# Rotary attention: wider operand transfers, shift rows moved within SBUF, blanks set during the layernorm, per-batch work spread over the loop

**Profile.** How to read it: one execution, slowest core, us unless ns; L and a number is a source line. 1 busy time by engine, 2 the same in 40 slices (tenths; PEclk the granted TensorE clock), 3 DMA queues, 4 the chain that set the end, 5 groups by cost and what they waited for, 6 DMA issues and landing times. The chain is left out here.

```text
span 2974.0 us, 63073 instructions
## 1 busy us (share of the span) xinstructions
PE 2355.0 (79%) x25313; PEld 1614.2 (54%) x25365; DVE 2155.7 (72%) x3993; ACT 1552.5 (52%) x3983; POOL 261.3 (9%) x279
## 2 busy tenths in 40 slices
PE   6777777777777777779948999999878757777677
PEld 5676676666666666654415666666323222222376
DVE  6999999999999999961036777787267656664365
ACT  3556555656665566543245777776411134555344
POOL 0000000000000000000021010100024301110422
PEclk9878888888888888879978999999989978999788
DMA  5111011111111110101039999995100011110421
GB/s 177 31 30 31 23 25 30 31 31 30 30 31 31 31 31 18 29 24 45 0 105 229 247 231 242 234 235 133 36 0 0 0 48 47 41 40 13 172 59 63
DMA packets 200042, 214.37 MB, mean 72 GB/s; under 512 B 32150, under 2 KB 185766, under 8 KB 194310
## 3 DMA queue, kind: packets, MB, share of 16 engines
q1 hardware_dynamic: 197353, 205.39, 26.3%
q0 software_dynamic: 2400, 4.95, 0.5%
HBM read 138.16 MB, written 74.74 MB: 72 GB/s over the span
## 5 line engine op out<-in xcount | busy, mean ns | idle before, releaser
L1387 DVE TENSOR_REDUCE ra_top<-ps 128x1 f32<-128x512 f32 x256 | 161.2, 684 | 96.4 <-PE ps L1191 90.8
L2718 DVE TENSOR_REDUCE dl_ZO<-dl_XP 128x64 f32<-128x128 f32 (+6 forms) x448 | 219.8, 491 | 15.4
L2714 DVE TENSOR_TENSOR dl_XP<-dl_ZO,dl_G 128x64 f32<-128x64 f32 (+6 forms) x448 | 194.7, 435 | 15.4
L1899 ACT ACTIVATE da_AB<-ps 128x384 f32<-128x384 f32 x256 | 124.7, 491 | 141.6 <-PE ps L1760 137.7
L1308 ACT ACTIVATE ra_PT<-ps 128x512 f32<-128x512 f32 x256 | 136.7, 597 | 117.5 <-PE ps L1210 116.7
L2052 DVE TENSOR_TENSOR ps<-ps,da_window 128x192 f32<-128x192 f32 (+1 forms) x256 | 101.3, 396 | 117.5 <-PE ps L1783 113.2
L1909 ACT ACTIVATE da_E<-ps,da_top 128x512 f32<-128x512 f32 x256 | 176.2, 688 | 17.3 <-DVE da_top L2055 16.9
L2055 DVE TENSOR_REDUCE da_top<-ps 128x1 f32<-128x512 f32 x256 | 177.0, 692 | 8.8
L1790 PE MATMUL ps<-ident,da_E 128*128 128x128 f32 x1024 | 168.3, 287 | 1.3 <-ACT da_E L1909 1.3
L2289 PE MATMUL ps<-X,dl_taps_q 128*128 128x128 f32 x1088 | 148.5, 304 | 0.0
L2289 PEld LDWEIGHTS ps<-X,dl_taps_q 128*128 128x128 f32 x1088 | 145.3, 220 | 1.8
(11 more groups left out here) (402 smaller groups left out, 5749.4 us busy)
## 6 DMA issues: line engine op xcount, KB each, us to landing
da_bands<-da_AB SPq DMA_DIRECT2D x128, 384.0 KB, 3.8
dl_Abc<-dl_ends SPq DMA_DIRECT2D x64, 512.0 KB, 6.1
da_window<-da_bands SPq DMA_DIRECT2D x128, 192.0 KB, 4.4
da_across<-da_bands SPq DMA_DIRECT2D x128, 192.0 KB, 4.5
da_parts<-da_split SPq DMA_DIRECT2D x64, 96.0 KB, 3.4
rf_We<-in_rf_We SPq DMA_DIRECT2D x1, 4608.0 KB, 23.1
da_K<-da_parts SPq DMA_DIRECT2D x16, 256.0 KB
da_Q<-da_parts SPq DMA_DIRECT2D x16, 256.0 KB
```

The source lines that it names most:

```text
L1387: eng.tensor_reduce(top[:, m % 2, u:u + 1], ps[:, score_bank(UNITS * m + u), :], AXX, ALU.max, negate=True).then_inc(s["maxima"], 1)
L1899: eng.activation(AB[:, j % STAGES, h, :, :], ps[:, band_bank(v), 0:2 * BAND].rearrange("p (k x) -> p k x", k=2), ACT.Copy)\
L2714: link(eng.tensor_tensor(XP[:, :, :, SB - t:], seen.unsqueeze(1).to_broadcast([P, 2, I, t + 1]), G[:, x:x + 2, keys][:, ::-1, :].unsqueeze ...
L2718: link(eng.tensor_reduce(ZO[:, to:to + 1 + (2 * I - 1) * CH:CH].rearrange("p (k i) -> p k i", k=2), XP[:, :, :, SB - 1 - t:], AXX, ALU.add))
```

**Old kernel.**

| what | us |
| --- | --- |
| time, median of 3 runs (2952.15 to 2956.07) | 2954.67 |
| span of the profiled execution | 2974.0 |
| first projection of rotary attention starts | 2416.63 |
| first score tile (L1191) starts | 2444.37 |
| first transposed tile (L1210) starts | 2467.39 |
| last exponential starts | 2737.92 |
| last instruction of the part (L1398) starts | 2749.38 |
| next layernorm's first product starts | 2750.38 |

**Computes.**

```python
def _L3_attn_ref(x, wq, wk, wv):
    xq = (x @ wq.T).reshape(B, S, N_HEAD, HEAD_DIM).astype(jnp.float32)
    xk = (x @ wk.T).reshape(B, S, N_HEAD, HEAD_DIM).astype(jnp.float32)
    xv = (x @ wv.T).reshape(B, S, N_HEAD, HEAD_DIM).astype(jnp.float32)
    cos, sin = _rope_cos_sin(S, HEAD_DIM)
    q = _apply_rope(xq, cos, sin)
    k = _apply_rope(xk, cos, sin)
    scores = jnp.einsum('bqhd,bkhd->bhqk', q, k) / jnp.sqrt(jnp.asarray(HEAD_DIM, dtype=q.dtype))
    attn = jax.nn.softmax(scores, axis=-1)
    out = jnp.einsum('bhqk,bkhd->bqhd', attn, xv)
    return out.reshape(B, S, N_HEAD * HEAD_DIM)

x = _layernorm(x + _L3_attn_ref(x, L3_attn_wq, L3_attn_wk, L3_attn_wv), axis=-1)
```

**Modification.**

- The replication moves from the read to the write: queries are written as 8 slots (parts 0,0,0,1,1,1,2,2), keys as 8 slots (0,1,2,0,1,2,0,1), in three transfers each. A group is then read by one transfer of 64 rows for each operand, after one of zeros.
- The rows of maxima go from SBUF to SBUF, in three transfers, with no DRAM buffer between.
- The constant rows of QS, KS and the blanks of V are set during the layernorm ahead, by GpSimd and VectorE.
- The first two batches are projected at the start (banks 0 to 7); VectorE does the adds and subtractions of the first batch's split, GpSimd those of the second.
- In the loop the division of the batch before goes over the first two groups (the reciprocal in four pieces), the value product to the second group, projections and splits of the batch after next to the last two groups and the next batch's first. The transpose of the maxima comes at unit 3 instead of 1. The last batch's placing is begun in the last iteration.

```diff
@@ -1063,13 +1063,15 @@
     LEAD = 2
     DEPTH = P
     COPIED = 4
+    PIECES = 4
+    DIVIDED = PIECES + 1
...
+    SLOTS = ROWS // DH
+    parts = [c.nc.dram_tensor(f"ra_parts{i}", (SIDES, SLOTS, P, T), BF16, kind="Internal").ap() for i in range(2)]
...
+        packed_ones = 1.0019378662109375
+
+        def packed_rows(tile):
...
+        def rotary_pool_blanks(eng):
+            eng.memset(packed_rows(KS), packed_ones).then_inc(s["ones"], 1)
+            eng.wait_ge(s["ones"], 1)
+            own = V[:, :, :, :, :].rearrange("p e k g (h c) -> p (e k) g h c", c=32)
+            for i in range(2):
+                eng.memset(own[:, :, i::2, :, 16 * i:16 * i + 16], 1.0)
+                eng.memset(own[:, :, i::2, :, 16 - 16 * i:32 - 16 * i], 0.0)
+
+        def rotary_vector_blanks(eng):
+            eng.memset(packed_rows(QS), 0.0)
+            eng.memset(zero[:, :].bitcast(F32), 0.0)
+
+        c.pool_blanks, c.vector_blanks = rotary_pool_blanks, rotary_vector_blanks
...
-        PACKING = ((QS, 0, 0, 0, 3, 1), (KS, 1, 0, 0, 2, 3), (QS, 0, 3, 1, 3, 1), (KS, 1, 6, 0, 1, 2), (QS, 0, 6, 2, 2, 1))
-        PACKS = len(PACKING) + 1
+        REPEATED = ((0, 0, 3), (1, 3, 3), (2, 6, 2))
+        CYCLED = ((0, 3), (3, 3), (6, 2))
+        WRITES = len(REPEATED) + len(CYCLED)
+        PACKS = 3
...
         def project_bank(b, i):
-            return SIDE_BANK if b else i
+            return NPROJ * b + i if b < 2 else SIDE_BANK
+
+        def token_bank(b):
+            return SIDE_BANK if b else 3
...
-            def write(b):
-                for j in range(SIDES):
-                    eng.wait_ge(s["split"], b * SIDES + j + 1)
-                    eng.dma_start(parts[b % 2][j].rearrange("a p t -> p a t"), split[:, j, :, :]).then_inc(s["written"], 16)
+            def write_queries(b):
+                eng.wait_ge(s["split"], b * SIDES + 1)
+                for part, first, times in REPEATED:
+                    eng.dma_start(parts[b % 2][0, first:first + times].rearrange("i p t -> p i t"),
+                                  split[:, 0, part, :].unsqueeze(1).to_broadcast([P, times, T])).then_inc(s["written"], 16)
+
+            def write_keys(b):
+                eng.wait_ge(s["split"], b * SIDES + 2)
+                for first, count in CYCLED:
+                    eng.dma_start(parts[b % 2][1, first:first + count].rearrange("i p t -> p i t"),
+                                  split[:, 1, 0:count, :]).then_inc(s["written"], 16)
 
             def pack(m):
                 b, g = m // GROUPS, m % GROUPS
-                eng.wait_ge(s["written"], 16 * SIDES * (b + 1))
                 if b:
                     eng.wait_ge(s["tscores"], UNITS * (m - GROUPS + 1))
-
...
                 eng.dma_start(QS[ROWS:ROWS + PARTS, g, :, :].rearrange("p h t -> p (h t)"), zero[:, :]).then_inc(s[f"packed{m % 3}"], 16)
+                eng.wait_ge(s["written"], 16 * WRITES * (b + 1))
+                for tile, side in ((QS, 0), (KS, 1)):
+                    buf = parts[b % 2][side, 0]
+                    src = bass.AP(buf.tensor, buf.offset + g * QUAD * T, [[HEADS * T, ROWS], [1, QUAD * T]])
+                    eng.dma_start(tile[0:ROWS, g, :, :].rearrange("p h t -> p (h t)"), src).then_inc(s[f"packed{m % 3}"], 16)
...
             def shift_rows(m):
-                g, buf = m % GROUPS, notes[m % 2]
...
                 eng.wait_ge(s["parted"], m + 1)
-                eng.dma_start(buf, shifts[:, :, :]).then_inc(s["noted"], 16)
-                eng.wait_ge(s["noted"], 16 * (m + 1))
...
-
-            write(0)
-            eng.wait_ge(s["ones"], 1)
-            pack(0)
-            eng.wait_ge(s["scores"], 1)
-            for m in range(1, LEAD + 1):
+                for part in range(PARTS):
+                    dst = QS[ROWS + part:ROWS + part + 1, g, :, :].rearrange("p h (t q) -> p (h t) q", t=QT)
+                    eng.dma_start(dst, shifts[:, part, :]).then_inc(s["shifts"], 16)
+
+            write_queries(0)
+            write_keys(0)
+            for m in range(LEAD + 1):
                 pack(m)
+            write_queries(1)
+            write_keys(1)
             shift_rows(0)
...
@@ -1155,27 +1184,26 @@
                     pack(m + LEAD + 1)
                 if m + 1 < NITER:
                     shift_rows(m + 1)
-                if g == 0 and b + 1 < B:
-                    write(b + 1)
+                if g == 0 and b and b + 1 < B:
+                    write_queries(b + 1)
+                    write_keys(b + 1)
...
         @block.tensor
         def _(eng):
             def project(b, i):
-                if b:
+                if b >= 2:
                     eng.wait_ge(s["multiplied"], b * NPROJ + i)
-                if b and i == 0:
-                    eng.wait_ge(s["kept"], GROUPS * (b - 1) + 2)
-                if b >= 2 and i == 0:
-                    eng.wait_ge(s["divided"], 2 * (b - 1))
...
             def token_values(b):
                 if b:
-                    eng.wait_ge(s["multiplied"], NPROJ * (b + 1))
-                bank = SIDE_BANK if b else 4
+                    eng.wait_ge(s["divided"], divided(b - 1))
+                else:
+                    eng.wait_ge(s["multiplied"], NPROJ)
+                bank = token_bank(b)
...
-            def turn(m, values, divided):
+            def turn(m):
+                b, g = m // GROUPS, m % GROUPS
...
+            def put(b, den, bank, halves):
+                for i in halves:
+                    mm = eng.matmul(ps[:, bank, :], place[:, den, i, :], OS[:, i, :], start=i == 0, stop=i == 1)
+                if 1 in halves:
+                    mm.then_inc(s["placed"], 1)
 
             eng.wait_ge(s["loaded"], 16)
-            for i in range(NPROJ):
-                project(0, i)
+            for b in range(2):
+                for i in range(NPROJ):
+                    project(b, i)
             token_values(0)
-            eng.wait_ge(s["ones"], 6)
             for U in range(UNITS):
                 matrix(U)
-            turn(0, 1, 0)
...
@@ -1257,36 +1292,46 @@
                         transposed(n + 2)
                     if n and v % QUAD == 0:
                         mix((n - 1) // UNITS, (n // QUAD - 1) % QT)
-                    if v == 1 and m + 1 < NITER:
-                        turn(m + 1, min((m - 1) // GROUPS + 2, B) if m else 1, (m - 1) // GROUPS if m else 0)
-                    if g == 0 and b and v in (4, 6):
-                        put(b - 1, int(v == 4))
-                    if g == 0 and b + 1 < B:
-                        if 8 <= v < 8 + NPROJ:
-                            project(b + 1, v - 8)
-                        if v == 13:
-                            token_values(b + 1)
+                    if v == 3 and m + 1 < NITER:
+                        turn(m + 1)
+                    if g == 0 and b and v == 6:
+                        eng.wait_ge(s["kept"], m + 2)
+                        eng.wait_ge(s["taken"], 2 * b)
+                        put(b - 1, 1, SIDE_BANK, (0, 1))
+                    if g == 1 and b and v == 6:
+                        eng.wait_ge(s["kept"], m + 2)
+                        put(b - 1, 0, SIDE_BANK, (0, 1))
+                    if g == 1 and b + 1 < B and v == 12:
+                        eng.wait_ge(s["kept"], m + 2)
+                        token_values(b + 1)
+                    if g >= 2 and b + 2 < B and v in (6, 10):
+                        eng.wait_ge(s["kept"], m + 2)
+                        project(b + 2, 2 * (g - 2) + (v == 10))
+                    if m == NITER - 1 and v in (8, 10):
+                        eng.wait_ge(s["taken"], 2 * B - 1)
+                        put(B - 1, int(v == 8), int(v == 10), (0,))
             mix(NITER - 1, QT - 1)
-            put(B - 1, 1)
-            put(B - 1, 0)
+            eng.wait_ge(s["taken"], 2 * B)
+            put(B - 1, 1, 0, (1,))
+            put(B - 1, 0, 1, (1,))
...
-            high(0, 0)
-            high(0, 1)
-            middle(0, 0)
-            middle(0, 1)
-            eng.wait_ge(s["ones"], 4)
+            for j in range(SIDES):
+                high(0, j)
+                middle(0, j)
             values(0)
+            for j in range(SIDES):
+                high(1, j)
+                middle(1, j)
             keep(0)
             for m in range(NITER):
                 b, g = m // GROUPS, m % GROUPS
@@ -1326,34 +1372,30 @@
                     exponential(m, v)
                     if v == 2 and g % 2 == 0 and m:
                         take((m - 1) // GROUPS, (g // 2 + 1) % 2)
-                    if v == 3 and m + 1 < NITER:
+                    if v == 5 and m + 1 < NITER:
                         keep(m + 1)
-                    if g == 0 and b + 1 < B:
-                        if v == 12:
-                            high(b + 1, 0)
-                        if v == 14:
-                            high(b + 1, 1)
-                            values(b + 1)
-                        if v == 15:
```

(154 more changed lines are left out.)

33 lines of the change are left out of this document (14 added, 19 removed).

**Estimate beforehand.** TensorE was taken to set the pace, with waits around each batch's first iteration; gains of 60 and 6 in the loop, 5 at the start and 3 at the end sum to 74, less 2 gives 72: 2883 us, range 2862 to 2908.

**Effect.** The kernel now needs 2.7% less time.

The changed kernel takes 2876.84 us (median of 4 runs, 2876.09 to 2881.28) beside 2955.37 us of the kernel before: 78.5 us less, ratio 0.9734 with a 95% interval of 0.9719 to 0.9749. The forecast was 2883 us.

A forecast was written before the change was run, and what follows sets the result against it.

The forecast's parts named there:

- The loop: Score tiles of all batches: waits in and after each batch's first iteration shrink, period 74.9 to 53 to 55 us.
- three batch changes: Passage from one batch to the next in the loop: 20 us less in each of three, 60 in all.
- the tail: End of the scores: the last division no longer holds it up, some 6 us more gained.
- the excess of VectorE: In the loop, VectorE's 7.5 us a batch exceed its slack a little where the reciprocal pieces bunch.
- Rows of maxima behind the packs: At batch changes, their transfer queued behind the next batch's packs; TensorE waited and VectorE sat idle 7.60 us at 2584.13.
- The start: Before the loop: blanks leave the path, second pack waits no longer, writes of 2 MB eat half; 5 us gained.
- The end: After the last scores: placing half done before the 3.36 us reciprocal, second placing no longer follows it; 3 us gained.
- Late packs: Deduction from the summed gain for packs that come late: 2 us, leaving 72 us.
- The rival of the prediction: Wider writes ahead of maxima rows hold TensorE at start and after writes, ending near 2965 us; 0.03 slower by over 0.2%.

**Why the prediction was right.**

The forecast was 2883 us, 72 less than before, with a range of 2862 to 2908. Measured were 2876.84 us, 78.5 less and inside the range. "The part" below is rotary attention in the trace, from its first projection to the end of its last sum; it became 79.4 us shorter (333.4 to 254.0).

**The loop, forecast 60 us for three batch changes and 6 for the tail: measured 65.5.** The reading was that TensorE sets the pace, and that it waits once a batch: reciprocal and projections take turns through one bank of PSUM, and the rows of maxima stand behind the next batch's packs (the reads of its operands). It was right, and is the main cause of the outcome: with this work put back into the first iteration of each batch, and all transfers and blanks as changed, the kernel took 2933.13 us, and 54.1 of the 79.4 us in the part were lost again.

The sizes inside it were off, and in part cancelled by luck. All 30 us between 45 us of undisturbed tiles and the period of 74.9 us were taken for waits; TensorE was idle for only 16.9 us of it, and the rest was its own side work and tiles at a low clock behind the waits (mean clock 0.93). What stays was put at some 4 us of TensorE's projections, value products and placings, which with a period of 53 to 55 us leaves 4 to 6 us for the excess of VectorE. Measured in the new kernel, the side work was 4.1 + 1.2 + 3.8 = 9.0 us a batch, more than double, and the excess of VectorE 0.9 us, the only wait of TensorE for maxima in a batch. The new period came out at 54.9 us with projections, and 51.5 without, because the two errors nearly cancel.

Nor was the gain even. The first batch gave 15.6 us, the next two 20.0 and 26.5, the tail 3.5. The third period was 78.0 us before, with waits of 8.2 and 2.3 us for tiles on VectorE; and after, it holds no projections, since those of the second batch are made at the start, those of the third and fourth in the first two periods. This move of four projections out of the loop is worth some 3.4 us (54.9 less 51.5), and was not in the forecast.

**Rows of maxima behind the packs.** Right in the mechanism. With the once-a-batch work put back, and wide packs and the direct path in SBUF kept, the rows were ready at 2479.86 (us from the span's start) and issued at 2485.95, 6.1 us later, and TensorE waited 4.10 us. In the kernel before, the issue came 4.9 us late, and the rows' write to DRAM then took 7.4 us while narrow packs were under way. The direct path has no share in the gain of the changed kernel: with the rows over DRAM again the part took 254.1 us against 254.0. In the changed kernel the next batch's parts are written in time: in the second batch the issues of the writes end at 2516.30 and the pack is issued at 2519.20, and the rows, ready at 2523.76, are issued at 2523.78.

**The start, forecast 5 us: measured 10.1.** This term of the sum was mis-sized. It is made of three pieces.

- Up to the issue of the first pack, 16.3 us became 16.0. With the old narrow writes, and the blanks moved, it was 14.1: the blanks gave 2.2 us, and the 2 MB of writes took back 1.9. The forecast let the writes eat half of a gain of some 10.
- The first scores followed the first pack's issue after 5.0 us and no longer after 11.4: 6.3 us, which were not priced at all.
- From the first scores to the first transposed tile, 23.0 us became 19.5: the second pack no longer waits for the first scores, as the prediction said; there TensorE had been idle for 2.56 us.

The blanks, too, are worth more than the memset of 3.47 us ahead of the multiplies, by which they were priced: with them put back the start took 11.2 us more, since a memset of 6.88 us further down ended 0.07 us before the first score tile. In the kernel before it ended at 2442.14, 2.2 us before the packs were in, and so was hidden; with packs this fast it would have been the limit.

**The end, forecast 3 us: measured 3.7.** Right: the second placing no longer stands behind the reciprocal (2.92 us before).

**Late packs, forecast to cost 2 us: nothing.** No row of maxima kept a matmul of the changed loop waiting. The rival of the prediction, in which the wider writes hold TensorE up by 25 us at the start and by 20 after each write, did not show: there is no such wait, and the start became shorter.

The separate prices do not add up to 79.4: the spreading of the once-a-batch work 54.1, blanks 10.3, old transfers 8.0, each put back alone, 72.4 together. The other 7 belong to the changes jointly. Under the old schedule transfers and blanks together save 25.3 us in the part (333.4 to 308.1), and 17.8 of these in the loop (270.5 to 252.7), where they shorten stalls that the new schedule does not have; put back one by one under the new schedule they cost 18.3, 16.4 of it at the start, where together they gave only 6.6 under the old one.

**What to carry to other kernels.**

In a software pipeline, work that comes once a batch should be laid out by the slack of each unit and not where it becomes possible: here four projections cost 2 us each in consecutive units through one bank (8 us a batch), and 0.9 us each at least four units apart (3.4 us a batch). Where one engine issues all transfers in program order, a wait for late data stands in front of everything behind it; look at what is queued ahead of a late transfer before its path is changed (the direct path for the rows of maxima was worth 0.1 us here). Constants belong in the idle time of the stage before: with them put back at the start, the part took 10.3 us more.

**What the runs showed of the hardware.**

- A memset of 3 rows by 8192 bf16 took 6.88 us on VectorE; one of 64 rows by 4096 32-bit words took 3.47 us there and 3.51 us on GpSimd, and one of 128 rows by 4096 again 3.47 us on VectorE. The number of rows did not matter, the elements of a row did.
- Two transfers of 64 rows (256 KB each) landed 5.0 us after the first issue, where five of 24, 48, 24, 16 and 16 rows (512 KB in all) and one of zeros took 11.4, 4.1 of them for the issues. The rows were of 4 KB in both; the busy share over all 16 DMA engines was one to two tenths in the slow case, and mostly seven to nine tenths in the fast one.
- The reciprocal of 128x512 takes 3.35 us, about five times a product of the same size (0.68); in pieces of 128x128 it takes 0.95 us each, 3.8 in all. With the division in one place again, in one piece, the part took 7.7 us more.
